# Folding the softmax sums of the first slots pass onto GpSimd

**Profile.** One profiled execution on the slowest core, in us unless ns is written; L12 is line 12 of the kernel. 1 busy time (PEld: TensorE's weight loads), 2 busy tenths in 40 slices (PEclk: granted clock), 3 DMA queues, 4 the chain that ended last, 5 costly groups with the idle time before them and its releaser, 6 DMA issues. The chain is left out here.

```text
span 4615.5 us, 70998 instructions
## 1 busy us (share of the span) xinstructions
PE 4002.0 (87%) x24296; PEld 2398.7 (52%) x24408; DVE 3213.3 (70%) x4707; ACT 2255.0 (49%) x3512; POOL 1823.0 (39%) x1341
## 2 busy tenths in 40 slices
PE   3877777877997699999999999999985888779999
PEld 1444444444897333333333333333325777679998
DVE  4555555545222477777777777777768999879998
ACT  1444444457664355555555555555542322235554
POOL 1000000004700755555555555555404555434444
PEclk9999999999999699999999999999997999989999
DMA  3111111122322000000000000000001000000000
GB/s 72 30 30 30 29 28 27 31 95 91 118 76 83 8 5 5 5 5 5 5 5 5 5 5 5 6 5 5 1 19 46 0 0 0 0 23 8 8 8 9
DMA packets 87457, 108.77 MB, mean 24 GB/s; under 512 B 14529, under 2 KB 59585, under 8 KB 86593
## 3 DMA queue, kind: packets, MB, share of 16 engines
q1 hardware_dynamic: 78994, 88.34, 8.1%
q0 software_dynamic: 8192, 16.79, 1.3%
HBM read 41.13 MB, written 37.75 MB: 17 GB/s over the span
## 5 line engine op out<-in xcount | busy, mean ns | idle before, releaser
L1709 ACT ACTIVATE c_probs<-c_ps_scores,c_shift,c_key_scale 128x512 f32<-128x512 f32 x1024 | 740.1, 773 | 662.1 <-PE c_ps_scores L1765 662.1
L443 DVE TENSOR_REDUCE a_neg_max<-a_ps_max 128x1 f32<-128x384 f32 (+3 forms) x704 | 428.0, 637 | 308.4 <-PE a_ps_max L571 304.4
L1542 POOL TENSOR_TENSOR c_square<-c_raw 128x512 f32<-128x512 f32 x256 | 287.6, 1123 | 802.0 <-ACT c_raw L1722 801.7
L1765 PE MATMUL c_ps_scores<-c_queries,c_keys 64*128 64x512 f32 x2048 | 579.7, 643 | 15.4 <-issue 15.4
L1779 PE MATMUL c_ps_out<-c_probs,c_v 128*64 128x512 f32 x2048 | 555.7, 621 | 1.2 <-DVE c_outT L1672 1.1
L1549 POOL TENSOR_TENSOR c_inverse<-c_norm,c_power 128x8 f32<-128x8 f32 x256 | 554.3, 2165 | 0.6 <-DVE c_norm L1632 0.6
L1666 DVE RECIPROCAL c_rsum<-c_ps_sum 128x512 f32<-128x512 f32 x128 | 429.7, 3357 | 140.3 <-PE c_ps_sum L1789 139.5
L504 ACT ACTIVATE a_probs<-a_ps_st 128x768 f32<-128x768 f32 x256 | 207.2, 809 | 431.5 <-PE a_ps_st L584 429.9
L1765 PEld LDWEIGHTS c_ps_scores<-c_queries,c_keys 64*128 64x128 f32 x2048 | 154.3, 185 | 374.6 <-ACT c_probs L1709 206.3
L2057 POOL TENSOR_TENSOR d_expd<-d_expd,d_total 128x1024 f32<-128x1024 f32 x128 | 244.7, 1912 | 233.7 <-DVE d_total L2098 233.7
L569 PE MATMUL a_ps_max<-a_heads_k,a_heads_q 128*128 128x128 bf16 (+3 forms) x1006 | 274.9, 309 | 64.3 <-DVE a_neg_max L443 47.8
(11 more groups left out here) (277 smaller groups left out, 8510.4 us busy)
## 6 DMA issues: line engine op xcount, KB each, us to landing
a_heads_q<-a_parts_q SPq DMA_DIRECT2D x192, 64.0 KB
a_heads_k<-a_parts_k SPq DMA_DIRECT2D x192, 64.0 KB
b_sorted_rows<-b_nothing SPq DMA_DIRECT2D x46, 256.0 KB, 3.1
b_w_in<-b_sorted_rows SPq DMA_DIRECT2D x46, 256.0 KB, 2.9
routed_given<-b_w_in SPq DMA_DIRECT2D x46, 256.0 KB, 2.0
out_dram<-x_rows SPq DMA_DIRECT2D x64, 64.0 KB, 1.5
b_w_in<-in_w_W SPq DMA_DIRECT2D x1, 2048.0 KB, 10.2
b_w<-in_w_W SPq DMA_DIRECT2D x8, 256.0 KB
```

The costliest lines, as they stand in the source:

```text
L443: nc.vector.tensor_reduce(neg_max[:, qt, h:h + k], ps_max[:, u % 2, 0:k * cols].rearrange("p (h c) -> p h c", c=cols), AX.X, ALU.max, nega ...
L1542: nc.gpsimd.tensor_tensor(square[i % 2][:, :], raw[i % RAWS][:, :], raw[i % RAWS][:, :], ALU.mult).then_inc(square_ready, 1)
L1709: nc.scalar.activation(probs[pair % 2][:, kt, odd, :], ps_scores[:, 2 * half + odd, :], ACT.Exp, bias=shift[:, h:h + 1], scale=key_scale[p ...
L1765: last = mm(ps_scores[:, 2 * half + odd, :], keys[par][own, pair, kt * P:(kt + 1) * P], queries[par][own, pair, :], start=True, stop=True)
```

**Old kernel.**

| what | value |
|---|---|
| median time of 3 runs | 4623.67 us |
| profiled execution, its own time | 4617.29 us |
| its span | 4615.5 us |
| whole span: busy PE, DVE, ACT, POOL | 4002.0, 3213.3, 2255.0, 1823.0 us |
| stretch 3600 to 3750 us (first pass): busy PE, DVE, ACT, POOL | 131.28, 146.42, 45.12, 80.76 us of 150 |
| stretch 3750 to 3900 us (first pass): busy PE, DVE, ACT, POOL | 131.81, 146.28, 44.07, 82.14 us of 150 |
| granted TensorE clock in both stretches | 1.00 |

**Task.**

```python
logits = (jnp.einsum('tzd,ed->tze', x, phi_w) + phi_b).reshape(t, z, n, p)
D = jax.nn.softmax(logits, axis=3)
C = jax.nn.softmax(logits, axis=2)
X_tilde = jnp.einsum('tznp,tzd->npd', D, x)
...
Y = jnp.einsum('tznp,npH->tzH', C, Y_tilde)
```

**Modification.** Before VectorE sums, GpSimd adds the last sixteen exponentials of each expert to the first sixteen, into a new buffer `folded` of two halves. VectorE then sums sixteen values of each expert instead of thirty-two. GpSimd's order in a step becomes: fold of half 0, weights of the tile before's half 1, low part of the rows two tiles ahead, fold of half 1, weights of half 0. It runs one step more than before.

```diff
@@ -1975,6 +1975,8 @@
             slots = sb("d_slots", [P, SLOT_TILES, D])
             expd3 = [*expd, sb("d_expd2", [P, ALL_SLOTS])]
 
+            folded = sb("d_folded", [P, 2, SEXPERTS // 2, SLOTS // 2])
+
 
             phiT_in, phi_first = expd3[2], expd[0]
             others, first = sb("d_others", [P, 1]), sb("d_first", [P, 1])
@@ -1998,6 +2000,7 @@
                 sem("d_logits_made"), sem("d_peak_ready"), sem("d_shifted"), sem("d_exp_done"))
             total_ready, inverse_ready, weights_ready, mixed = (
                 sem("d_total_ready"), sem("d_inverse_ready"), sem("d_weights_ready"), sem("d_mixed"))
+            folds_made = sem("d_folds_made")
             slots_made = sem("d_slots_made")
             clipped, slot_stats, slot_mv, slot_var, slot_rstd, slot_normed, slot_tanh = (
                 sem(f"d_{n}") for n in ("clipped", "slot_stats_ready", "slot_mv_ready", "slot_var_ready", "slot_rstd_ready",
@@ -2048,18 +2051,34 @@
                     rows_rest(pool, rest, 0, 0)
                     rows_rest(pool, rest, 1, 1)
 
+                    def half_of(buf, half):
+                        return expd3[buf][:, half * HALF:(half + 1) * HALF].rearrange("p (e s) -> p e s", s=SLOTS)
+
+                    def fold(n, buf, half):
+                        e = half_of(buf, half)
+                        pool.wait_ge(exp_done, 2 * n + half + 1)
+                        above_zero(pool, total_ready, 2 * n + half - 1)
+                        nc.gpsimd.tensor_tensor(folded[:, half, :, :], e[:, :, 0:SLOTS // 2], e[:, :, SLOTS // 2:], ALU.add)\
+                            .then_inc(folds_made, 1)
+
+                    def weigh(n, buf, half):
+                        e = half_of(buf, half)
+                        pool.wait_ge(inverse_ready, 2 * n + half + 1)
+                        nc.gpsimd.tensor_tensor(e, e, total[:, half, :].unsqueeze(2).to_broadcast([P, SEXPERTS // 2, SLOTS]),
+                                                ALU.mult).then_inc(weights_ready, 1)
+
                     def step(n, buf):
-                        for half in range(2):
-
-                            pool.wait_ge(exp_done, 2 * n + half + 1)
-                            pool.wait_ge(inverse_ready, 2 * n + half + 1)
-                            e = expd3[buf][:, half * HALF:(half + 1) * HALF].rearrange("p (e s) -> p e s", s=SLOTS)
-                            nc.gpsimd.tensor_tensor(e, e, total[:, half, :].unsqueeze(2).to_broadcast([P, SEXPERTS // 2, SLOTS]),
-                                                    ALU.mult).then_inc(weights_ready, 1)
-                            if half == 0 and there(n + 2 if isinstance(n, int) else n):
+                        if there(n):
+                            fold(n, buf, 0)
+                        if there(n - 1 if isinstance(n, int) else n):
+                            weigh(n - 1, (buf + 2) % 3, 1)
+                        if there(n):
+                            if there(n + 2 if isinstance(n, int) else n):
                                 rows_rest(pool, rest, n + 2, (buf + 2) % 3)
-
-                    tiles_in_threes(pool, step, 0)
+                            fold(n, buf, 1)
+                            weigh(n, buf, 0)
+
+                    tiles_in_threes(pool, step, 1)
                     pool.wait_ge(slot_mv, 1)
                     nc.gpsimd.tensor_tensor(var[:, :], mv[:, :, 1], power[:, 1, :], ALU.add).then_inc(slot_var, 1)
                     pool.wait_ge(slot_var, 1)
@@ -2089,11 +2108,10 @@
 
                     def invert(n, buf, half):
                         seen = 2 * n + half
-                        dve.wait_ge(exp_done, seen + 1)
+                        dve.wait_ge(folds_made, seen + 1)
 
                         above_zero(dve, weights_ready, seen - 1)
-                        e = expd3[buf][:, half * HALF:(half + 1) * HALF].rearrange("p (e s) -> p e s", s=SLOTS)
-                        nc.vector.tensor_reduce(total[:, half, :], e, AX.X, ALU.add).then_inc(total_ready, 1)
+                        nc.vector.tensor_reduce(total[:, half, :], folded[:, half, :, :], AX.X, ALU.add).then_inc(total_ready, 1)
                         dve.wait_ge(total_ready, seen + 1)
                         nc.vector.reciprocal(total[:, half, :], total[:, half, :]).then_inc(inverse_ready, 1)
```

**Estimate beforehand.** VectorE bounds the first pass before the change, GpSimd after it: pitch 3.45 us, 0.43 us less, 128 times, is 55 us off 4623.7, with about 1 us back at the end: 4570 us, 4551 to 4602 in 8 cases of 10.

**Outcome.** Faster: a run takes 1.4% less time than it did.

The kernel with the change took 4555.07 us (median of 4 runs, 4548.92 to 4562.1); the kernel before took 4623.05 us in the same comparison (4 runs). The ratio is 0.9856, with a 95% interval of 0.9841 to 0.9872, so 68 us came off. The forecast was 4570 us.

A forecast was written before the change was run, and what follows sets the result against it.

The forecast's parts named there:

- VectorE bounds the pass: First pass over the tiles: VectorE's four operations on a half tile have hardly any idle time, at 3.88 us a half tile.
- 0.53 us come off it: VectorE's sum, reading 512 elements instead of 1024, loses about 0.53 us each half tile, with 0.68 us from an earlier stage.
- 3.88 - 0.53 = 3.35 us: The time per half tile in the first pass that VectorE alone would allow after the change.
- The price of the fold: GpSimd's added addition of 512 elements per half tile takes about 1.26 us, on a straight line between measured sizes.
- the bottleneck passes to GpSimd: First pass: with the fold, GpSimd needs 3.40 us a half tile instead of 2.14 and becomes the limit.
- an allowance of 0.05: First pass: 0.05 us a half tile for small waits between closely matched engines, giving a pitch of 3.45 us.
- The 3.40 us: GpSimd's need per half tile in the first pass: fold 1.26, weights 1.91 and half of a 0.45 us row operation.
- later weights and a sum one half behind: First pass: TensorE multiplies two tiles behind and VectorE sums one half behind, so neither delay should reach the pitch.
- the 1 us allowed: End of the first pass: about 1 us of the gain is given back there.
- The remark that GpSimd's new order makes the low parts of the rows earlier: First pass: the rows' low parts come earlier in GpSimd's order; no size was given.
- The way to a slower end: Strided fold costing GpSimd over 1.8 us makes the pitch 3.94 us or more; at 2.0 us, 4657 us; slower had chance 0.04.

**Why the prediction was right, and where a step failed.**

The main cause: VectorE sets the pitch of the half tiles (the time from one to the next) in the first pass, before and after the change, and its sum became 0.53 us shorter (1208 to 675 ns) in each of 128 half tiles. The pitch fell by the same amount, from 3.882 to 3.355 us. Over the pass that makes 66.9 us, where the medians differ by 68 and the profiled executions by 65. With VectorE's sum shortened alone, without a fold and in the old order, the kernel took 4554.14 us at a pitch of 3.353 us, as good as with the whole change (4555.07 us). TensorE looked full too (149 of 150 us), but with less work on VectorE and GpSimd the same matmuls went at a pitch of 3.152 us.

- That VectorE bounds the pass, and that 0.53 us come off it, was right. The sum of 512 elements was taken from another stage's reduction of the same size (678 ns) and measured 675.
- That 3.88 - 0.53 = 3.35 us is what VectorE alone would allow was right to the hundredth. A difference of two durations of one engine was subtracted from a measured pitch, so the overlaps of the records dropped out, and with them the 0.3 us that each sixth half tile takes longer.
- The price of the fold was right: a straight line between 4.50 us for 2048 elements and 0.45 us for 128 gave 1.26 us; it took 1.29.
- The step that failed is that the bottleneck passes to GpSimd, at 3.40 us, with a pitch of 3.45 us after an allowance of 0.05. VectorE kept the pace, at 3.355 us. The 3.40 us came from adding GpSimd's durations; from start to start the same operations took 3.33 us in the trace after, as each record runs 0.04 to 0.05 us into the next. With VectorE's sum cut further, to eight values of each expert, GpSimd became the limit, fully busy, at 3.308 us. So its term was 0.07 to 0.09 us too high and the allowance for waits wasn't needed: 0.095 x 128 = 12 us of the 15 us between the forecast of 4570 and the measured 4555. The rest lies within the spread of the runs (4549 to 4562 us).
- The Trainium skill, Perfetto Trace Analysis, section GPSIMD Engine Instruction, advises to time GpSimd's instructions by the spacing of their starts rather than by the reported duration. The trace agrees: 6.66 us of spacing for two half tiles whose durations sum to 6.89.
- So the time fell into the range (4551 to 4602 us), 4 us from its low end, with the wrong engine named as the bottleneck. That was luck in part: VectorE's 3.35 us and GpSimd's 3.40 were close enough for one range to hold both.
- That later weights and a sum one half behind don't reach the pitch was right: VectorE waited for a fold once in the pass, 1.5 us, at the last half tile. The pass's end, from the start of the last subtraction to that of the last matmul into the slots, grew from 8.4 to 9.2 us, near the 1 us allowed.
- The remark that GpSimd's new order makes the low parts of the rows earlier was worth nothing: with the new order alone the kernel took 4618.51 us against 4620.54 of before (95% interval of the ratio 0.9985 to 1.0004), and TensorE's waits for those parts, 26.0 us in the pass, were 29.5.
- The way to a slower end, a fold above 1.8 us, didn't come about: all 128 folds took 1.275 to 1.319 us.

**What to carry to other kernels.**

When work moves from a full engine to one with room, the gain is the full engine's own saving as long as the receiver's new total stays under the new pitch; here it did by about 0.03 us. Take the receiver's total from the spacing of its starts where it works back to back, since adding durations gave 3.40 us in the forecast, and 3.44 with the durations of the trace after, against 3.33 by starts, and so named the wrong bottleneck. After such a move several engines can look full at once: shorten the work of one at a time to see which holds the pace, as a further 0.26 us off VectorE here gave only 0.05 us of pitch.

**What the runs showed of the hardware.**

VectorE and GpSimd worked side by side for nearly all of the pass, and neither slowed the other in a way that shows: the subtraction took 1223 to 1226 ns with GpSimd at 99% and 1223 to 1225 with it at 54%, and the weights' median went from 1912 to 1917 ns. The Trainium skill, SBUF — State Buffer, section Who interferes with whom, says that a VectorE reduction never contends with GpSimd on this chip, and that an operation with at most one SBUF input doesn't either outside certain modes. The trace agrees for the sums: 674 to 687 ns in 128 of them with GpSimd at 99%, and 674 to 685 with it at 63%, without the fold. The Trainium skill, Perfetto Trace Analysis, section Optimizing Scalar/DVE Operations, warns that moving work between these two engines might not help, as they share a read port; here it helped by VectorE's full saving.

GpSimd's multiplication with a broadcast operand is cheaper by element than its addition of two full operands. The weights took 1.92 us for 1024 elements in the kernel after, and 1.06 for 512 where GpSimd multiplied half of them, so (1917 - 1062)/512 = 1.67 ns an element; the fold's 1286 ns for 512 and a subtraction's 4502 ns for 2048, both in the kernel after, make (4502 - 1286)/1536 = 2.09 ns. The runs don't tell whether the broadcast, the operation or the way the operands lie in memory is the cause.

TensorE's granted clock was 1.00 in both stretches of the pass before and after, while its busy time in them went from 131 to 149 of 150 us.
